# A graph-network kernel's prologue as one block, its one-hots of four tiles in one operation

### What is the reference?

```python
def _L0_gnn_ref(x, edge_index, W1, b1, W2, b2):        # twice: relu((h + segment_sum(h[src], dst)) @ W + b)
...
def _L1_gnn_ref(x, edge_index):                        # segment_sum, relu, segment_sum
...
def _L2_gnn_ref(x, e, nvec, edge_index, ...):          # flux network on the edges' ends, weighed by nvec, segment_sum
...
    scores = jnp.sum(Q[tgt] * K[src], axis=-1) * SCALE + edge_bias[edge_type]
    ...                                                # softmax over each target's edges
    weighted = V[src] * attn[..., None]
    out = jax.ops.segment_sum(weighted, tgt, num_segments=num_nodes)
...
x = _layernorm(x + _L0_gnn_ref(...), axis=-1)
x = _layernorm(x + _L1_gnn_ref(...), axis=-1)
x = _layernorm(x + _L2_gnn_ref(...), axis=-1)
x = _layernorm(x + _L3_gnn_ref(...), axis=-1)
```

### Which lines change?

The loads go out from two queues, in the block in which everything else of the prologue runs under semaphores of its own. ScalarE empties most turns. The count table is cleared in 13 pieces. The column arithmetic is ten operations and no longer masks padding edges by itself. Edge bias, bases times three, checks and flags are computed in the front stage, between batches, with the stores of the flags; the accumulator of the edge stages is cleared there too. In the loop the four source one-hots of a unit are one operation. Beside the lines shown, lines removed from the old prologue are left out.

```diff
+    def load_tiles(eng, to, flat, w, s):
+        c = P * w
+        eng.dma_start(to[:, 0:fk, :], flat[0:fk * P * c].rearrange("(k r c) -> r k c", r=P, c=c)).then_inc(s, 16)
+        eng.wait_ge(pads, 1)
+        eng.dma_start(to[0:fr, fk, :], flat[fk * P * c:full * c].rearrange("(r c) -> r c", c=c)).then_inc(s, 16)
+        eng.dma_start(to[fr:fr + 1, fk, 0:rest * w], flat[full * c:E * w].rearrange("(r c) -> r c", r=1)).then_inc(s, 16)
...
     with nc.Block() as block:
+        @block.sync
+        def _(sp):
+            load_tiles(sp, dst_raw, dst, 1, in_dst)
+            sp.dma_start(xs[:, :, :], chunks_of(x)).then_inc(in_x, 16)
+            for c in range(2):
+                sp.dma_start(pair_w1[c * D:(c + 1) * D, c * D:(c + 1) * D], W1).then_inc(in_x, 16)
+            load_tiles(sp, nv_rows, edge_attr_2.rearrange("e d -> (e d)"), 2, in_nv)
...
         @block.gpsimd
...
+            pool.iota(iota3, [[3, UL - 1]], base=3, channel_multiplier=0, allow_small_or_imprecise_dtypes=True)
+            pool.iota(kcol, [[0, 1]], base=0, channel_multiplier=1, allow_small_or_imprecise_dtypes=True).then_inc(consts, 1)
+            pool.iota(iota_l[:, :], [[1, UL]], base=0, channel_multiplier=0, allow_small_or_imprecise_dtypes=True)
+            pool.iota(icols, [[1, NB * UL]], base=0, channel_multiplier=0)
+            for a0 in range(0, NB * CW // 4, CW // 2):
+                pool.memset(counts_flat[:, a0:min(a0 + CW // 2, NB * CW // 4)], 0.0)
...
+            v.tensor_tensor(third[:, :], third[:, :], kmod, ALU.add)
+
+            v.wait_ge(in_dst, 48)
+            v.tensor_scalar(lastp, dst_raw[:, :, P - 1], 1.0, None, ALU.add)
+            v.tensor_copy(dst_rows, dst_raw).then_inc(cast_d, 1)
+            v.wait_ge(in_src, 48)
+            v.tensor_copy(src_rows, src_raw).then_inc(cast_s, 1)
+            v.wait_ge(turned_s, 1)
+            v.tensor_copy(src_i[:, 0:4 * P], bank[2])
+            v.tensor_copy(src_i[:, 4 * P:T], bank[3][:, 0:T - 4 * P]).then_inc(kept_s, 1)
+            v.wait_ge(kept_s, 1)
+            dve(v, v.tensor_scalar(q_i, src_i[:, :], 1.0 / NP, 0.5 / NP, ALU.mult, ALU.add))
+            dve(v, v.tensor_copy(q_f, q_i))
+            dve(v, v.scalar_tensor_tensor(out=rem, in0=q_f, scalar=float(-NP), in1=src_i[:, :], op0=ALU.mult, op1=ALU.add))
+            below = q_i.bitcast(F32)
+            dve(v, v.tensor_scalar(below, rem, 0.0, None, ALU.is_lt))
+            v.scalar_tensor_tensor(out=srcp16, in0=below, scalar=float(NP), in1=rem, op0=ALU.mult, op1=ALU.add)
+            dve(v, v.tensor_tensor(q_f, q_f, below, ALU.subtract))
+            v.wait_ge(based, 1)
+            v.tensor_copy(base_i[:, :], bank[4][0:1, 0:NU])
+            dve(v, v.tensor_tensor(rem.rearrange("p (u j) -> p u j", j=UT), dst_f[:, :].rearrange("p (u j) -> p u j", j=UT),
+                                   bank[4][:, 0:NU].unsqueeze(2).to_broadcast([P, NU, UT]), ALU.subtract))
+            v.scalar_tensor_tensor(out=cidx, in0=q_f, scalar=float(UL), in1=rem, op0=ALU.mult, op1=ALU.add)
+            v.tensor_copy(base[:, :], bank[4][:, 0:NU])
...
+            def turn_rows(rows, banks, s):
+                for k in range(TK):
+                    mm = pe.transpose(bank[banks[k // 4]][:, (k % 4) * P:(k % 4 + 1) * P], rows(k), ident[:, :])
+                mm.then_inc(s, 1)
+
+            pe.wait_ge(ident_made, 1)
+            pe.wait_ge(cast_d, 1)
+            turn_rows(lambda k: dst_rows[:, k, :], (0, 1), turned_d)
+            pe.wait_ge(cast_s, 1)
+            turn_rows(lambda k: src_rows[:, k, :], (2, 3), turned_s)
+            pe.wait_ge(kept_d, 1)
+            pe.matmul(bank[4][:, 0:NU], first_row, dst_f[:, :].rearrange("p (u j) -> p u j", j=UT)[:, :, 0],
+                      start=True, stop=True).then_inc(based, 1)
+            pe.matmul(bank[5][:, 0:TK], sel4, dst_rows[:, :, 0], start=True, stop=True)
+            pe.matmul(bank[5][:, 8:8 + TK], shift, lastp, start=True, stop=True).then_inc(small, 1)
+            pe.wait_ge(in_x, 48)
+            for q in range(12):
+                pe.transpose(bank[(6, 7, 0)[q // 4]][:, (q % 4) * NP:(q % 4 + 1) * NP],
...
+            pe.transpose(bank[1][0:D, 0:NP], xs[:, NB - 1, :], ident[0:NP, 0:NP]).then_inc(x_turned, 1)
+            pe.wait_ge(in_nv, 48)
+            pe.wait_ge(kept_s, 1)
+            nv2 = nv_rows.rearrange("p k (c d) -> p k d c", d=2)
+            turn_rows(lambda k: nv2[:, k, 0, :], (2, 3), nv_turned)
+            pe.wait_ge(x_kept, 1)
...
+            pe.matmul(bank[1][0:NP, 0:D], pairs_t[0:D, 12 * NP:13 * NP], pair_w1[0:D, 0:D], start=True, stop=True
+                      ).then_inc(x_times, 1)
+            pe.wait_ge(nv_kept, 1)
+            turn_rows(lambda k: nv2[:, k, 1, :], (2, 3), nv_turned)
+            pe.wait_ge(nv_kept, 2)
+            pe.wait_ge(cast_t, 1)
+            turn_rows(lambda k: typ_rows[:, k, :], (2, 3), nv_turned)
+
...
+        @block.scalar
+        def _(act):
+            def keep_rows(to, banks):
+                act.copy(to[:, 0:4 * P], bank[banks[0]])
+                return act.copy(to[:, 4 * P:T], bank[banks[1]][:, 0:T - 4 * P])
+
+            load_tiles(act, src_raw, src, 1, in_src)
+            load_tiles(act, typ_raw, edge_type_4, 1, in_typ)
+            act.dma_start(eb_b[:, :], edge_bias.rearrange("k h -> (k h)").partition_broadcast(P)).then_inc(in_typ, 16)
+            act.wait_ge(turned_d, 1)
+            keep_rows(dst_f, (0, 1)).then_inc(kept_d, 1)
+            act.wait_ge(in_typ, 64)
+            act.copy(typ_rows, typ_raw).then_inc(cast_t, 1)
+            act.wait_ge(small, 1)
+            act.copy(base_r, bank[5][:, 0:TK])
+            act.copy(last_r, bank[5][:, 8:8 + TK])
+            act.wait_ge(x_turned, 1)
+            for c in range(3):
+                act.copy(pairs_t[:, c * 4 * NP:(c + 1) * 4 * NP], bank[(6, 7, 0)[c]][:, 0:4 * NP])
+            act.copy(pairs_t[0:D, 12 * NP:13 * NP], bank[1][0:D, 0:NP]).then_inc(x_kept, 1)
+            act.wait_ge(nv_turned, 1)
+            keep_rows(nvec[:, :, 0], (2, 3)).then_inc(nv_kept, 1)
+            act.wait_ge(x_times, 1)
+            for c in range(4):
+                m = min(8, NB - 8 * c)
+                act.activation(first_y[:, 8 * c:8 * c + m, :], bank[(6, 7, 0, 1)[c]][0:NP, 0:m * D].rearrange("p (b d) -> p b d", d=D),
+                               ACT.Copy, scale=ONE)
+            act.wait_ge(nv_turned, 2)
+            keep_rows(nvec[:, :, 1], (2, 3)).then_inc(nv_kept, 1)
+            act.wait_ge(nv_turned, 3)
+            keep_rows(typ_f, (2, 3))
...
                 if firsts:
                     add_first((u.i - 1) * TURN + u.o, u.o)
                 prior(v, counted, u, 2)
+                v.tensor_tensor(is_src[u.slot(2)], icols[:, 0:P].unsqueeze(1).to_broadcast([P, UT, P]),
+                                srcp16[:, bass.ds(u.n * UT, UT)].unsqueeze(2).to_broadcast([P, UT, P]), ALU.is_equal)
                 for j in range(UT):
                     c = bass.ds(u.n * UT + j, 1)
-                    v.tensor_scalar(is_src[u.slot(2)][:, j, :], icols[:, 0:P], srcp[:, c], None, ALU.is_equal)
                     ins = v.tensor_scalar(is_col[u.slot(2)][:, j, :], icols, cidx[:, c], None, ALU.is_equal)
                 ins.then_inc(spread, 1)
             units(v, step, begin)
...
+            def turn_flags():
+                pe.wait_ge(flags_made, 1)
+                for k in range(TK):
+                    mm = pe.transpose(bank[6 + k // 4][:, (k % 4) * P:(k % 4 + 1) * P], flag_r[:, k, :], ident[:, :])
+                mm.then_inc(flag_turned, 1)
+
...
+
+            def window_bases():
+                v.tensor_scalar(base3_i[:, :], base[0:1, :], 3.0, None, ALU.mult)
+                v.tensor_tensor(dcol[:, :].rearrange("p (u j) -> p u j", j=UT), dst_f[:, :].rearrange("p (u j) -> p u j", j=UT),
+                                base[:, :].unsqueeze(2).to_broadcast([P, NU, UT]), ALU.subtract)
+                dve(v, v.tensor_tensor(mask[:, 0:NU - 1], base[:, 1:NU], base[:, 0:NU - 1], ALU.is_le))
+                dve(v, v.tensor_reduce(bad_base[:, :], mask[:, 0:NU - 1], X, ALU.max))
+
+            def window_checks():
+                for edge, a, op, bound, test in ((bad_full, dcol[:, :], ALU.max, float(UL), ALU.is_ge),
+                                                 (bad_edge, dcol[:, :], ALU.min, 0.0, ALU.is_lt)):
+                    dve(v, v.tensor_reduce(edge[:, :], a, X, op))
+                    dve(v, v.tensor_scalar(edge[:, :], edge[:, :], bound, None, test))
+                    dve(v, v.tensor_tensor(bad_base[:, :], bad_base[:, :], edge[:, :], ALU.add))
+
+            def flags():
+                halves = dst_rows.rearrange("p k (s c) -> p k s c", s=2)
+                same2, real2 = (a.rearrange("p (k s) -> p k s", s=2) for a in (mask[:, 0:2 * TK], mask[:, 16:16 + 2 * TK]))
+                v.tensor_tensor(same2, halves[:, :, :, 0], halves[:, :, :, P // 2 - 1], ALU.is_equal)
```

(237 more changed lines are left out.)

14 lines of the change are left out of this document (3 added, 11 removed).

### Where does the old version spend its time?

How to read it: one execution, slowest core, us unless ns; L and a number is a source line. 1 busy time by engine, 2 the same in 40 slices (tenths; PEclk the granted TensorE clock), 3 DMA queues, 4 the chain that set the end, 5 groups by cost and what they waited for, 6 DMA issues and landing times. The chain is left out here.

```text
span 3030.9 us, 51857 instructions
## 1 busy us (share of the span) xinstructions
PE 1916.9 (63%) x13242; PEld 1537.4 (51%) x13242; DVE 1687.1 (56%) x4587; ACT 1460.9 (48%) x5964; POOL 1554.3 (51%) x1600
## 2 busy tenths in 40 slices
PE   1155557998478898787877774255555555555553
PEld 1122225997366676666656664244444444444442
DVE  4999997457344444545444444255555555555544
ACT  0133332002366556656665640066666666666660
POOL 0300000000577777777777740177777777777750
PEclk9799999999698878989898976555555555555555
DMA  1000000001455555555555530222222222222210
GB/s 46 6 6 0 0 0 1 2 2 48 123 144 144 141 142 141 142 142 143 142 144 143 144 84 19 60 69 70 69 68 70 67 70 67 70 69 68 69 43 12
DMA packets 157107, 226.54 MB, mean 75 GB/s; under 512 B 79654, under 2 KB 118597, under 8 KB 157013
## 3 DMA queue, kind: packets, MB, share of 16 engines
q0 software_dynamic: 62720, 180.33, 21.7%
q1 hardware_dynamic: 94293, 45.09, 5.5%
HBM read 215.83 MB, written 9.43 MB: 74 GB/s over the span
## 5 line engine op out<-in xcount | busy, mean ns | idle before, releaser
L2504 POOL DMA_INDIRECT mem<-rows_d,src_i x784 | 766.3, 977 | 255.9 <-issue 238.2
L2504 POOL DMA_INDIRECT mem<-kv_d,src_i x784 | 742.2, 947 | 297.9 <-issue 238.6
L3007 ACT ACTIVATE mem<-mem 128x16 f32<-128x16 f32 x3136 | 632.7, 293 | 3.2
L2726 ACT ACTIVATE mem<-psum,ab 128x512 f32<-128x512 f32 x294 | 201.6, 686 | 402.3 <-PE psum L2673 246.8
L2744 ACT ACTIVATE mem<-mem 128x64 f32<-128x64 f32 x1568 | 383.7, 336 | 0.0
L2988 PE MATMUL psum<-ident,mem 8*128 8x8 f32 x784 | 183.2, 358 | 271.5 <-DVE mem L2925 271.5
L2988 PEld LDWEIGHTS psum<-ident,mem 8*128 8x128 f32 x784 | 174.0, 322 | 297.9 <-DVE mem L2925 297.9
L2698 PEld LDWEIGHTS psum<-mem 128*128 128x128 f32 x1568 | 276.4, 208 | 94.5 <-issue 87.3
L1195 PE MATMUL psum<-mem 128*125 128x500 bf16 x784 | 208.8, 389 | 180.0 <-DVE mem L1182 141.0
L2591 DVE TENSOR_REDUCE mem<-mem 128x8 f32<-128x512 f32 x98 | 67.4, 688 | 422.2 <-ACT mem L2731 422.2
L2673 PE MATMUL psum<-mem,abd 128*128 128x512 f32 x392 | 240.0, 697 | 85.1 <-ACT mem L2726 85.1
(11 more groups left out here) (330 smaller groups left out, 3027.7 us busy)
## 6 DMA issues: line engine op xcount, KB each, us to landing
mem<-rel_d SPq DMA_DIRECT2D x392, 64.0 KB
mem<-rows_d,src_i POOLq DMA_INDIRECT x784
mem<-kv_d,src_i POOLq DMA_INDIRECT x784
win<-split_d SPq DMA_DIRECT2D x392, 7.5 KB
mem<-flag_d SPq DMA_DIRECT2D x196, 8.0 KB
rows_d<-agg SPq DMA_DIRECT2D x3, 627.0 KB
rows_d<-hid SPq DMA_DIRECT2D x3, 627.0 KB
mem<-rows_d SPq DMA_DIRECT2D x1, 1562.5 KB
```

What stands on the lines that cost most here:

```text
L2504: pool.indirect_dma_start(self.rows[u][:, j, 0:self.width], None, self.tab, bass.IndirectOffsetOnAxis(ap=src_i[:, c:c + 1], axis=0)).then_ ...
L2726: act.activation(to, bank[src_bank][:, :], ACT.Relu, bias=ab[:, i:i + 1]).then_inc(out, 1)
L3007: ins = act.activation(out[:, j, c], r[:, j, D + h * HD:D + (h + 1) * HD], ACT.Copy, scale=out[:, j, D + h:D + h + 1])
```

### How fast was the old version?

| stretch | from, us | to, us | what runs |
|---|---|---|---|
| loads | 0 | 23.5 | edge columns, nodes, one queue (SyncE) |
| prologue | 23.5 | 131.7 | VectorE mostly; TensorE idle but for turns |
| counting | 131.7 | 494 | VectorE busy, 196 units |
| front stage | 494 | about 790 | TensorE 60.0 of 60 us busy from 560 to 620, VectorE 38.1 |
| edges | about 790 | 3030.9 | gathers, ScalarE, TensorE |

### What was expected?

The prediction took the prologue's barrier-closed chain, mostly on VectorE, and VectorE in the counting loop as bounds, with TensorE limiting the later batches. 3034 - 99 (prologue) - 8 (loop) + 3 (moved work) = 2930 us, range 2898 to 2952.

### Faster or slower?

Change in run time: -3.2%.

The changed kernel takes 2936.2 us (median of four runs, 2934.47 to 2938.36), 0.9677 of the time before (95% interval 0.9663 to 0.9692): 98.3 us less than the 3034.49 us beside it. 2930 us were predicted.

The account below looks back on a forecast made before the run.

Parts of the forecast that it names:

- The loop starts at 33 us, as the edge vectors' three turns set the end: Prologue: loads by 20 to 24 us, then three turns of about 3.4 us; loop at 33 us, about 99 us less.
- the clearing of the table falls into the wait for the loads: Prologue: clearing the count table, in pieces, happens while the loads are awaited; no separate size given.
- The loop gains 8 us: Counting loop: one operation of about 0.60 us replaces four of 0.64 us together; 0.04 us a unit over 196 units.
- the case of twice that rate: Counting loop: the two-input operation takes 0.30 us, so 60 us more would go; chance one in ten.
- that of half the rate: Counting loop: broadcast 16-bit operands take 1.2 us a unit, adding 110 us; with 36 us TensorE delay, 3081 us; slower 0.02.
- What moves behind counting costs 3 us in the front stage, since two PSUM halves cover the overhang: Batches behind counting: some 27 us of bias and 9 us of checks go into VectorE's idle time; 3 us charged in all.
- the 5.49 us of the prediction: Batches behind counting: VectorE's idle time, over which the moved bias and checks were to be spread.
- the flags' seven transposes, which were put at 1.7 us: Work moved behind counting: TensorE gains seven transposes, 1.7 us, within the 3 us charged in all.
- The sum of 104 us: Whole kernel: 99 us off the path to the loop and 8 us in the loop, less 3 us charged behind counting.

### Why was the prediction right, and where two of its steps were not?

The main cause of the 98 us is the stretch ahead of counting: the loop starts at 37.85 us in place of 131.72, which is 93.9 of the span's 99.4 us. VectorE carried most of that stretch before (busy for 82 of its 108 us), and two runs take out its largest single pieces. With the edge bias alone put back there, the loop started 24.7 us later and the kernel took 0.9749 of the time before in place of 0.9677, about 22 us more. With GpSimd's clearing of the count table alone moved away from VectorE's column operations in the kernel before, the operation of 16.82 us took 0.57 us and the loop started 16.7 us earlier. The rest, about 52 us, is read from the two traces and was not run apart. Before, the stretch was 23.1 us of casts and turns one after the other, 17.8 us of bases, flags, checks and stores, 30.7 us of bias and 36.6 us of column arithmetic, each with its barriers. Now casts, turns, bases and column arithmetic share one block of 17.4 us, in which the column arithmetic takes 7.2 us in place of some 19 without the hold and lies beside the turns.

- **The loop starts at 33 us, as the edge vectors' three turns set the end.** It started at 37.85 us. The step that failed is that the clearing of the table falls into the wait for the loads. It lay there in time, but it held VectorE: its copy beside GpSimd's thirteen pieces took 15.88 us, until 19.28 us, and the casts came only at 20.43. With six pieces on GpSimd and seven on ScalarE the casts came at 11.64 us, the edge vectors were turned as they landed (20.48 us), and the loop started at 30.77 us, 7.1 us earlier. So the chain from the edge vectors on shows only with less of the clearing in VectorE's way, and even there TensorE waited just 0.30 us for them, and the node features' products and ScalarE's copies stand between the turns. The Trainium skill, SBUF — State Buffer, section "SBUF: two separate sides", says that VectorE's two-port modes and GpSimd contend for one pair of ports, held exclusively for the whole instruction. The 16.82 us beside 16.91 agree with it. Thirteen instructions in place of one did not let VectorE in between.
- **The loop gains 8 us.** It gained 9.0. The operation for four tiles was put at 0.60 us by the rate of a two-input operation on 896 elements (1.09 us), and took 0.60 us; four operations of 0.16 us went. Neither the case of twice that rate (0.30 us, 60 us more) nor that of half the rate (1.2 us) came. The Trainium skill, VectorE: DVE Perf Modes, section "What auto-detection actually checks", asks for the doubled rate of a two-input operation that every tensor be 16-bit with a step of one. The source indices here are 16-bit but each is repeated along the row, and 0.60 us for 512 elements agree with it.
- **What moves behind counting costs 3 us in the front stage, since two PSUM halves cover the overhang.** The size was near, 4.0 us, and partly by luck, as the reason was wrong. In the first run TensorE does not only wait for a free half; it turns each sum two steps after the batch, in its own order, and stood 3.21 us for a sum that VectorE could add up only after a bias group of 6.9 us, in a place where its gap had been 3.92 us (the 5.49 us of the prediction is the gap of the third run). Behind the wait its granted clock was 0.50, and 13 products took 2.31 us in place of 1.27. From sum to sum the first run lost 3.1 us by the wait, 1.3 us behind it and 0.8 us by the flags' seven transposes, which were put at 1.7 us and took 0.93 us of TensorE; 1.2 of these 5.2 us came back elsewhere in the stage. With the bias group alone moved to the third run, the first run's last sum came 4.3 us earlier, and nearly the same time was lost at the end of the third run, where TensorE then waited 2.02 us for a sum and ran at 0.53 behind it. So the halves covered groups behind the second and the fourth batch of the third run without a wait, but not groups behind the fourth and the fifth, with only a batch of one block to follow.
- **The accumulator's clearing**, moved on GpSimd to the fourth run, held VectorE again: a cast beside it took 3.02 us for 0.29. It cost nothing that shows: VectorE still had 1.33 us of idle time ahead of the next sum, which came 13.17 us after the last one, as before (13.18).

The sum of 104 us was 4.6 too large: 5.1 too much in the prologue and 1.0 too little charged in the front stage, against 1.0 more in the loop and 0.5 in the edge stages.

### What carries over to other kernels?

Before work is moved to an engine that looks idle, ask who stands still while it runs. Here GpSimd's clearing held VectorE's copies, casts and one-input operations from SBUF to SBUF until it ended (16.82, 15.88 and 3.02 us), and cutting it into pieces issued back to back didn't help. A copy out of PSUM beside it kept its 0.42 us, and the same clearing on ScalarE cost VectorE nothing. Work fits into an engine's gaps only if the consumer in order behind the gap can wait. Measure the gap at the very place where the piece goes (3.92 us for a piece of 6.9, not the 5.49 of another run), and find the first instruction that needs the next result, not only the buffers. A wait of TensorE costs more than its length where the granted clock falls behind it: behind the 3.21 us, 13 products took 2.31 us in place of 1.27.

### What did the runs show of the hardware that was not expected?

- Thirteen GpSimd memsets of 1.3 us in a row held one VectorE copy for 15.88 us; six held it for 7.08. VectorE came in after the last of the series, never between. In the loop's first units, where each of four GpSimd operations waits for the one before, VectorE did get its operations in, one after each of the four.
- An idle time of TensorE of 3.21 us, and one of 2.02 us, was each followed by some 3 us at a granted clock of about 0.5, with the clock at 1.00 before.
- ScalarE cleared 1574 words per partition in about 1.3 us (seven in 9.27 us), as fast as GpSimd.
